# Ranks two turns later, classes in eight operations, and fifteen tiles ahead of the edges in a gated graph layer with paged experts

## The chip, the cores and the metric

One NeuronCore of a Trainium2 chip runs the whole program. The metric is the device time in microseconds (us); the time given is the median of three runs. One further run was recorded by the hardware profiler. Its engines are TensorE (PE; PEld is its weight load), VectorE (DVE), ScalarE (ACT), GpSimd (POOL) and SyncE (SP), which here only issues DMAs.

## What is computed

10,000 rows of 512 floats (79 tiles of 128 rows, padded), 5,000 edges (40 tiles of 128), and eight experts, all in float32:

```python
xn    = layernorm(x)
trans = xn @ w2 + b2
gate  = sigmoid(xn @ w3 + b3)
agg   = segment_sum((xn @ w1)[dst] * edge_weight[:, None], src, 10000)
x     = x + trans + gate * (relu(agg + b1) - trans)
g     = layernorm(x) @ Wg                       # 8 logits per row
w     = softmax(top_2(g))                       # two experts per row
y     = sum over the two of  w_e * (silu(xm @ W[e]) * (xm @ V[e])) @ W2[e],  xm = layernorm(x)
out   = x + y
```

## The kernel before, in words

Every product is made from three float32r matmuls: each operand is split into a high part (ScalarE copies it, rounding) and a low part (VectorE subtracts). A product of one 128x512 tile with one 512x512 weight is 12 matmuls, 3 for each of 4 chunks of the contraction (`product`). Each tile has a gate product (with `w3`) and a trans product (with `w2`), together 24.

The program has five stages, written out by hand on each engine's queue; engines meet through counting semaphores, and each queue runs in its written order.

- **Start.** `w3` and `w2` are loaded, their column means are taken (VectorE sums the chunks in `chunks_added`, TensorE spreads the mean with `column_means`), subtracted (`centred`), and split (`weight_hi`, `weight_lo`). SP loads tiles two ahead (`load_tile`).
- **Tiles ahead.** The first `FIRST` = 9 tiles are computed. For such a "lead" tile GpSimd forms `keep * trans + x_in` (`base_of`), and SP stores this and the gate to `lead_rows` in HBM (`store_lead`, 512 KB). Beside it SP writes `b1` over the 20 MB of `agg` in 20 pieces of 1 MB (`fill`), one for each tile ahead and the rest in one row behind them; the slot table is blanked later (L470).
- **Edges.** 40 edge tiles; each is gathered by GpSimd (`gather`), normalised, summed with equal sources (`sums`), multiplied with `w1` (`messages`), and added to `agg` by an indirect DMA (`add_edges`). GpSimd waits for all of `filled` before the first addition. Half a lead tile is computed with each edge tile, so LEADS = FIRST + 20 = 29.
- **Turns.** One new tile each (50 of them), with its two products. In turn i VectorE mixes the tile of turn i-1 and, in 29 of the turns, a lead tile read back from HBM (`mix`; order and turns stand in the table `mixes`). GpSimd finishes the row block x1 (`x1_of`), SP stores it. TensorE transposes x1 a turn later (`x1_transpose`) and makes its logits (`logits`). VectorE finds the best two experts two turns behind (`best_of`). Every four tiles are a group g: `closed_in(i)` names the groups whose last tile is mixed in turn i. Two turns behind that VectorE gives each row its class, one of the 28 pairs of experts (`classes`), GpSimd counts the members (`count_members`, four additions in a chain), and TensorE ranks the rows (`ranks`, three matmuls). A turn later `slots_of` (VectorE) and `put_slots` (GpSimd, four indirect DMAs) put each row's number and weights into its slot. The expert weights are loaded, centred and split in between.
- **Pages.** After a tail (class sizes, the pages' table, a gather of the slots) each of 106 pages of 128 rows with the same pair of experts is gathered, computed and added to the output.

The order on TensorE's queue in a turn is what the change touches first (L1447 to L1450):

```python
                for b in mixed_in(i - 1):
                    logits(b)
                for g in closed_in(i - 2):
                    ranks(g)
```

and on GpSimd's (L696 to L706): `x1_of`, `put_slots` for `closed_in(i - 3)`, `b_rstd_of` for `closed_in(i - 1)` (the row scale of the second layernorm), `count_members` for `closed_in(i - 2)`, `a_rstd_of(t + 2)` (the scale of the first), `base_of(t)`. Behind the turns GpSimd clears the page buffers (L710 to L715).

## Time and profile before

| | |
|---|---|
| median of 3 runs | 1256.01 us (1255.41 to 1258.58) |
| the profiled execution | 1262.11 us |
| its span, first to last instruction | 1260.4 us |
| PE busy | 1123.4 us (89%) |
| DVE busy | 915.1 us (73%) |
| POOL busy | 891.6 us (71%) |
| ACT busy | 614.3 us (49%) |
| mean granted clock of PE | 0.939 of full |
| HBM traffic | 180 GB/s over the span |

Busy is the time in which at least one instruction of the engine runs; in the page it stands as a share of the span. The 40 slices of the page show how busy each engine is over time and the clock that PE was granted. An instruction's idle time is the time its engine stood still just before it, with the work that released it behind the arrow. All times of the trace are from the one profiled execution, 6.1 us above the median of the runs.

### The profile page before, as it was taken

The page shows a single profiled execution, that of the slowest core. Times are in us where ns is not written, and L with a number is a line of the kernel's source. Part 1 is how long each engine was busy: PE and PEld are TensorE (multiplying, and loading weights), DVE is VectorE, ACT ScalarE, POOL GpSimd, SP SyncE. Part 2 cuts the span into 40 slices and gives each one's busy share as a digit, 9 for nine tenths or more (in the row PEclk, how much of TensorE's full clock was granted, in tenths as well). Part 3 has the DMA queues.
Part 4 walks back from the last instruction along what each step waited for, and adds up shares of the span by engine and source line. Part 5 has one row for each costly group of instructions (what it writes and reads, how often), then busy time and mean ns, then how long its engine had stood idle before and what let it go on. Part 6 is the DMA issues. An engine that isn't in the chain of part 4 may idle for free. (4 is left out here: it accounts for less than half of the span.)

```text
span 1260.4 us, 23588 instructions
## 1 busy us (share of the span) xinstructions
PE 1123.4 (89%) x6486; PEld 967.8 (77%) x6486; DVE 915.1 (73%) x2187; ACT 614.3 (49%) x1527; POOL 891.6 (71%) x1013
## 2 busy tenths in 40 slices
PE   4786899999996999879999899981899999999997
PEld 3675777877775777768778787771799999999996
DVE  5583678888873987878788787871577777777775
ACT  3232333333332564556555565550466666666664
POOL 3862666776764678777778878885577777778775
PEclk9887899999998999979899998885899999999999
DMA  9899776776766667665656757530477778787620
GB/s 316 331 348 363 185 156 147 162 177 159 154 140 192 228 183 209 188 193 179 178 191 188 211 169 226 174 97 7 104 134 135 141 131 142 135 137 140 101 35 1
DMA packets 113596, 213.98 MB, mean 170 GB/s; under 512 B 21131, under 2 KB 26251, under 8 KB 113473
## 3 DMA queue, kind: packets, MB, share of 16 engines
q1 hardware_dynamic: 77792, 149.66, 37.2%
q0 software_dynamic: 35680, 62.81, 28.4%
q8 instruction: 61, 1.00, 0.3%
q14 instruction: 63, 0.51, 0.1%
HBM read 126.65 MB, written 99.91 MB: 180 GB/s over the span
## 5 line engine op out<-in xcount | busy, mean ns | idle before, releaser
L1343 PE MATMUL bank<-w_hi,xT_hi 128*128 128x512 f32 x632 | 269.3, 426 | 18.4 <-DVE gate_in L1003 11.9
L1343 PE MATMUL bank<-w_lo,xT_hi 128*128 128x512 f32 x632 | 258.0, 408 | 0.0
L1343 PE MATMUL bank<-w_hi,xT_lo 128*128 128x512 f32 x632 | 258.0, 408 | 0.0
L1496 PE MATMUL bank<-wV_parts,pageT_hi 128*128 x848 | 212.5, 341 | 1.8 <-DVE pageT_lo L948 1.8
L743 POOL DMA_INDIRECT out_rows<-page_out,row_of x106 | 169.3, 1597 | 63.1 <-issue 45.6
L1498 PE MATMUL bank<-wV_parts,pageT_lo 128*128 x848 | 189.6, 224 | 0.0
L1498 PEld LDWEIGHTS bank<-wV_parts,pageT_lo 128*128 128x128 f32 x848 | 164.1, 193 | 0.0
L1496 PEld LDWEIGHTS bank<-wV_parts,pageT_hi 128*128 128x128 f32 x848 | 161.5, 190 | 2.3 <-issue 2.2
L1343 PEld LDWEIGHTS bank<-w_hi,xT_hi 128*128 128x128 f32 x632 | 126.1, 200 | 47.3 <-DVE gate_in L1003 13.6
L1343 PEld LDWEIGHTS bank<-w_hi,xT_lo 128*128 128x128 f32 x632 | 125.7, 199 | 29.0
L1343 PEld LDWEIGHTS bank<-w_lo,xT_hi 128*128 128x128 f32 x632 | 126.3, 200 | 24.5 <-issue 0.5
L731 POOL DMA_INDIRECT page_x<-out_rows,row_of x106 | 112.3, 1059 | 41.5 <-issue 30.3
L587 POOL DMA_INDIRECT agg<-messages_out,target x40 | 65.3, 1634 | 87.9 <-DVE target L1112 42.6
L688 POOL DMA_INDIRECT slots<-meta,slot_i x79 | 89.7, 1136 | 35.6 <-issue 17.7
L541 POOL TENSOR_TENSOR a_rs<-a_ve,minus_half 128x1 f32<-128x1 f32 x79 | 57.1, 723 | 66.8 <-ACT a_ve L774 43.4
L948 DVE TENSOR_TENSOR xT_lo<-xT_in,xT_hi 128x512 fp32r<-128x512 f32 x79 | 77.9, 986 | 33.1 <-ACT xT_hi L768 32.9
L1303 DVE TENSOR_TENSOR z<-bank,z_low 128x256 f32<-128x256 f32 x106 | 45.0, 424 | 77.4 <-ACT z_low L908 77.4
L1514 PE MATMUL bank<-wO_hi,hT 128*128 x212 | 92.8, 438 | 0.1
L783 ACT ACTIVATE base_gate<-gate_in 128x512 f32<-128x512 f32 x79 | 49.7, 629 | 77.2 <-DVE gate_in L1003 76.9
L859 ACT ACTIVATE x1T<-bank 128x512 f32<-128x512 f32 x79 | 44.0, 596 | 88.3 <-PE bank L1348 88.2
L1418 PEld LDWEIGHTS bank<-wg_c,x1T 128*128 128x128 f32 x632 | 80.2, 196 | 7.3 <-ACT x1T L859 3.4
L1514 PE MATMUL bank<-wO_lo,hT 128*128 x212 | 83.8, 395 | 0.0
(182 smaller groups left out, 2800.9 us busy)
## 6 DMA issues: line engine op xcount, KB each, us to landing
agg<-b_all SPq DMA_DIRECT2D x20, 1024.0 KB, 6.2
xT_in<-in_xT SPq DMA_DIRECT2D x79, 256.0 KB, 3.3
x_in<-in_x SPq DMA_DIRECT2D x79, 256.0 KB, 3.1
agg_in<-agg SPq DMA_DIRECT2D x79, 256.0 KB, 4.3
out_rows<-x SPq DMA_DIRECT2D x79, 256.0 KB, 5.9
lead_rows<-base_gate SPq DMA_DIRECT2D x29, 512.0 KB, 4.1
lead_in<-lead_rows SPq DMA_DIRECT2D x29, 512.0 KB, 5.9
slots<-page_meta SPq DMA_DIRECT2D x1, 4480.0 KB, 25.6
```

The costliest lines, as they stand in the source:

```text
L541: nc.gpsimd.tensor_tensor(a_rs[t % 2][:, :], a_ve[t % 2][:, :], minus_half[:, 0:1], ALU.pow).then_inc(a_rstd, 1)
L587: pool.indirect_dma_start(out=agg, out_offset=bass.IndirectOffsetOnAxis(ap=target[:, k:k + 1], axis=0), in_=edge_msg[k % EDGE_SLOTS], in_o ...
L688: pool.indirect_dma_start(out=slots, out_offset=bass.IndirectOffsetOnAxis(ap=slot_i[:, q, j:j + 1], axis=0), in_=meta[:, q, j, :], in_offs ...
L731: pool.indirect_dma_start(out=page_x[s % PAGE_RING][:, :], out_offset=None, in_=out, in_offset=bass.IndirectOffsetOnAxis(ap=row_of[:, s:s ...
L743: pool.indirect_dma_start(out=out, out_offset=bass.IndirectOffsetOnAxis(ap=row_of[:, s:s + 1], axis=0), in_=page_out[s % 3][:, :], in_offs ...
L783: nc.scalar.activation(base_gate[t % 4][:, 1, :], gate_in[t % 2][:, :], ACT.Sigmoid).then_inc(gate_rdy, 1)
L948: nc.vector.tensor_tensor(out, whole, f32(high), ALU.subtract).then_inc(done, 1)
L1343: last = nc.tensor.matmul(ps, a[:, c, :], b[:, c, :], start=n == 0, stop=n == len(terms) - 1)
L1418: last = nc.tensor.matmul(p_lg[b % 2][:, 0:NE], x1T[b % 2][:, c, :], wg_c[:, c, :], start=c == 0, stop=c == C - 1)
L1496: nc.tensor.matmul(out_hi_lo, hi[:, c, :], weights[:, bass.ds(pair[e] * 2 * P, 2 * P)], start=c == 0, stop=False)
L1498: done = nc.tensor.matmul(out_hi_lo[:, 0:P], lo[:, c, :], weights[:, bass.ds(pair[e] * 2 * P, P)], start=False, stop=c == C - 1)
L1514: done = nc.tensor.matmul(p_y[s % 2][:, :], hT[s % 2][:, e, :], wOp[b][:, bass.ds(pair[e], 1), :].rearrange("p a d -> p (a d)"), start=n = ...
```

## The change

- `FIRST` goes from 9 to 15: 15 tiles ahead of the edges, LEADS 35, 44 turns. `X1_RING` goes from 6 buffers to 5; `trans` gets 3 instead of 2.
- A tile is mixed two turns behind its products instead of one; the last turn takes two.
- The ranks' matmuls and the slots come at `closed_in(i - 4)` (the matmuls at `closed_in(i - 2)` before, the slots at `i - 3`), and TensorE makes them between the gate product and the trans product. The counts have three sets.
- `classes` finds the pair by minimum and maximum of the two indices: 8 operations instead of 10.
- Page buffers are cleared by VectorE, 7 in turn 20 and 3 behind the turns, instead of by GpSimd behind the turns.
- `w3` and `w2` are centred and split chunk by chunk, and the products of tile 0 follow chunk by chunk.

```diff
-FIRST = 9
-X1_RING = 6
+FIRST = 15
+X1_RING = 5
+EARLY_PAGES = 7
...
-        if i > 0:
+        if i > 1:
+            now.append(LEADS + i - 2)
+        if i == TURNS:
             now.append(LEADS + i - 1)
...
-        earlier_of = sb("earlier_of", [P, 2, GROUP, NCLS], F32R)
+        earlier_of = sb("earlier_of", [P, 3, GROUP, NCLS], F32R)
...
-        trans = [sb(f"trans{i}", [P, D], F32, dense) for i in range(2)]
+        trans = [sb(f"trans{i}", [P, D], F32, dense) for i in range(3)]
...
+        BLANK_IN = 20
+        LAST_TURN = TURNS + 5
...
                 pool.wait_ge(member_rdy, g + 1)
-                after(pool, rank_ps, g)
+                after(pool, rank_ps, g - 1)
...
-                for g in closed_in(i - 3):
+                for g in closed_in(i - 4):
                     put_slots(g)
...
-            pool.wait_ge(w_lo, WOB + 1)
-            nc.gpsimd.memset(page_meta[:, :], 0.0).then_inc(blank_rdy, 1)
-            for i in range(PAGE_RING):
-                nc.gpsimd.memset(page_x[i][:, :], 0.0).then_inc(blank_rdy, 1)
...
+            def chunk_centre(w, c):
+                nc.vector.tensor_tensor(stage[STAGED[w]][:, c, :], stage[STAGED[w]][:, c, :], p_sumT[w][:, :],
+                                        ALU.subtract).then_inc(chunk_centred, 1)
...
+            def chunks_split(w):
+                dve.wait_ge(w_mean, CENTRED.index(w) + 1)
+                chunk_centre(w, 0)
+                for c in range(1, C):
+                    chunk_centre(w, c)
+                    chunk_low(w, c - 1)
+                chunk_low(w, C - 1)
...
             chunks_added(W3)
-            centred(W3)
+            xT_low(0)
+            chunks_split(W3)
+            chunks_added(W2)
             a_moments_of(0)
-            chunks_added(W2)
-            weight_lo(W3)
-            xT_low(0)
-            centred(W2)
+            chunks_split(W2)
...
-                nc.vector.tensor_copy(best_f[:, 0:n, :], best_i[:, q, 0:n, 0:2]).then_inc(best_f_rdy, 1)
+                first, second = best_i[:, q, 0:n, 0], best_i[:, q, 0:n, 1]
+                nc.vector.tensor_tensor(lower[:, 0:n], first, second, ALU.min).then_inc(pair_sorted, 1)
+                nc.vector.tensor_tensor(higher[:, 0:n], first, second, ALU.max).then_inc(pair_sorted, 1)
+                nc.vector.tensor_tensor(lo_first[:, 0:n], first, second, ALU.is_lt).then_inc(lo_first_rdy, 1)
...
+                nc.vector.scalar_tensor_tensor(code[:, 0:n], lower[:, 0:n], float(NE), higher[:, 0:n],
                                                ALU.mult, ALU.add).then_inc(code_rdy, 1)
-                nc.vector.scalar_tensor_tensor(code[:, 1, 0:n], best_f[:, 0:n, 1], float(NE), best_f[:, 0:n, 0],
-                                               ALU.mult, ALU.add).then_inc(code_rdy, 1)
-                for i, to in enumerate((first_is_lo, first_is_hi)):
...
-                nc.vector.tensor_tensor(member[:, q, 0:n, :], first_is_lo[:, 0:n, :], first_is_hi[:, 0:n, :],
-                                        ALU.add).then_inc(member_rdy, 1)
-                nc.vector.tensor_reduce(lo_first[:, 0:n], first_is_lo[:, 0:n, :], AXIS.X, ALU.add).then_inc(lo_first_rdy, 1)
+                nc.vector.tensor_tensor(member[:, q, 0:n, :], codes[:, :].unsqueeze(1).to_broadcast(wide),
+                                        code[:, 0:n].unsqueeze(2).to_broadcast(wide),
+                                        ALU.is_equal).then_inc(member_rdy, 1)
...
-                for g in closed_in(i - 3):
+                for g in closed_in(i - 4):
                     slots_of(g)
...
+                if i == BLANK_IN:
+                    wait_parts(dve, WOB)
+                    nc.vector.memset(page_meta[:, :], 0.0).then_inc(blank_rdy, 1)
+                    for p in range(EARLY_PAGES):
+                        nc.vector.memset(page_x[p][:, :], 0.0).then_inc(blank_rdy, 1)
...
+            for p in range(EARLY_PAGES, PAGE_RING):
+                nc.vector.memset(page_x[p][:, :], 0.0).then_inc(blank_rdy, 1)
...
+                for g in closed_in(i - 4):
+                    ranks(g)
                 for b in mixed_in(i - 1):
                     x1_transpose(b)
                 if t < TILES:
                     trans_product(t)
                 for b in mixed_in(i - 1):
                     logits(b)
-                for g in closed_in(i - 2):
-                    ranks(g)
```

How the order of the instructions moves shows in two places. TensorE, a turn of the middle in which a group is ranked, before: w_hi, w_lo and xT are the operands of a product, `wg_c,x1T` the logits, `member`, `slot` and `earlier_of` the three rank matmuls.

```order
L1343 MATMUL bank<-w_hi,xT_lo 128x512
L1418 MATMUL bank<-wg_c,x1T 128x8 x8
L1428 MATMUL bank<-member,behind_r 128x112
L1429 MATMUL bank<-slot,ones 128x112
L1431 MATMUL bank<-earlier_of,ones 128x112
L1343 MATMUL bank<-w_hi,xT_hi 128x512
L1343 MATMUL bank<-w_lo,xT_hi 128x512
```

TensorE, such a turn of the changed kernel:

```order
L1376 MATMUL bank<-w_lo,xT_hi 128x512
L1376 MATMUL bank<-w_hi,xT_lo 128x512
L1466 MATMUL bank<-member,behind_r 128x112
L1467 MATMUL bank<-slot,ones 128x112
L1469 MATMUL bank<-earlier_of,ones 128x112
L1381 MATMUL bank<-ident,x_1 128x128 x4
L1376 MATMUL bank<-w_hi,xT_hi 128x512
```

The rank matmuls moved from the end of a turn, behind the logits, to the middle of one two turns later, ahead of the transposes of x1.

GpSimd, two successive turns of the middle before: `x` are the x1 additions, `slots` the four indirect DMAs of `put_slots`, `b_ssq` and the two behind it `b_rstd_of`, `earlier_of` the counts.

```order
L655 TENSOR_TENSOR x_2<-x_2,base_gate 128x512
L688 DMA slots<-meta,slot_i 286720x4 x4
L662 TENSOR_SCALAR meta<-b_ssq 128x4
L664 COPY meta<-ids 128x4
L666 TENSOR_TENSOR meta<-meta,minus_half 128x4
L541 TENSOR_TENSOR a_rs<-a_ve,minus_half 128x1
L564 TENSOR_TENSOR base_gate<-trans,x_in 128x512
L655 TENSOR_TENSOR x_3<-x_3,lead_in 128x512
L655 TENSOR_TENSOR x_4<-x_4,base_gate 128x512
L676 TENSOR_TENSOR earlier_of<-earlier_of,member 128x28 x4
```

GpSimd, a turn of the changed kernel:

```order
L667 TENSOR_TENSOR x_3<-x_3,lead_in 128x512
L667 TENSOR_TENSOR x_4<-x_4,base_gate 128x512
L700 DMA slots<-meta,slot_i 286720x4 x4
L688 TENSOR_TENSOR earlier_of<-earlier_of,member 128x28 x4
L553 TENSOR_TENSOR a_rs<-a_ve,minus_half 128x1
L576 TENSOR_TENSOR base_gate<-trans,x_in 128x512
```

The slots of one group and the counts of the next now often stand in the same turn, the counts behind the slots; before they stood in different ones.

## Rows read from the trace of the kernel before

**Rows 1.** The page: two engines' busy time, and PE's granted clock in 40 slices.

```profile
PE 1123.4 (89%) x6486; PEld 967.8 (77%) x6486; DVE 915.1 (73%) x2187; ACT 614.3 (49%) x1527; POOL 891.6 (71%) x1013
PEclk9887899999998999979899998885899999999999
```

**Rows 2.** Busy time by stage: stretch and its length, busy us (instructions), PE clock, DMA, GB/s.

```profile
19.40:87.60 68.20, 56.37 (x228) 45.28 (x228) 46.12 (x89) 23.04 (x45) 49.37 (x203) 0.94 0.94 343
87.60:140.60 53.00, 37.97 (x160) 31.31 (x161) 23.41 (x68) 12.63 (x23) 17.30 (x18) 0.82 0.92 306
140.60:367.40 226.80, 216.03 (x1043) 176.59 (x1044) 188.26 (x473) 84.56 (x163) 157.71 (x144) 0.99 0.70 159
...
394.80:841.30 446.50, 410.35 (x2146) 347.11 (x2147) 361.53 (x843) 250.18 (x730) 343.63 (x371) 0.93 0.63 194
841.30:888.90 47.60, 14.22 (x67) 11.26 (x66) 12.49 (x59) 6.90 (x23) 29.42 (x44) 0.52 0.12 33
```

**Rows 3.** Waits of PE in the turns: us in total, times, longest.

```profile
PE bank L1431 <- POOL earlier_of L676: 20.4, 16, 4.9
PE bank L1428 <- DVE member L1215: 11.9, 7, 3.3
PE bank L1343 <- DVE gate_in L1003: 9.5, 2, 7.0
```

**Rows 4.** Timeline of PE behind one rank wait: start, us, instruction.

```profile
650.96 0.32 PE L1431 MATMUL bank<-earlier_of,ones 128*128 128x112 f32 x1 [1.48 <-POOL earlier_of L676]
...
651.65 0.39 PE L1343 MATMUL bank<-w_hi,xT_lo 128*128 128x512 f32 x1
651.88 0.40 PE L1343 MATMUL bank<-w_hi,xT_hi 128*128 128x512 f32 x1
...
652.90 0.63 PE L1343 MATMUL bank<-w_hi,xT_hi 128*128 128x512 f32 x1
653.33 0.63 PE L1343 MATMUL bank<-w_lo,xT_hi 128*128 128x512 f32 x1
```

**Rows 5.** Groups of POOL in the turns: busy us, mean ns, idle before.

```profile
L688 POOL DMA_INDIRECT slots<-meta,slot_i x71 | 81.8, 1152 | 30.8 <-issue 15.9 <-DVE slot_i L1237 14.6 <-ACT a_ve L774 0.3
...
L564 POOL TENSOR_TENSOR base_gate<-trans,x_in 128x512 f32<-128x512 f32 x49 | 69.0, 1408 | 0.0
...
L541 POOL TENSOR_TENSOR a_rs<-a_ve,minus_half 128x1 f32<-128x1 f32 x48 | 31.4, 654 | 46.9 <-ACT a_ve L774 23.5 <-DVE trans L1013 23.2
```

**Rows 6.** Timeline of SP: the last eight fills, and the blanking of the slots.

```profile
77.65 25.37 SPq L419 DMA_DIRECT2D agg<-b_all  x8
...
107.00 1.20 SPq L470 DMA_DIRECT2D slots<-page_meta  x1
```

**Rows 7.** Timeline of POOL at the first edges: idle time in brackets.

```profile
109.05 0.99 POOL L547 DMA_INDIRECT edge_x<-in_x,dst_i  x1 [18.10 <-issue]
...
121.70 1.59 POOL L587 DMA_INDIRECT agg<-messages_out,target  x1 [7.90 <-DMA agg<-messages_out,target]
...
133.32 1.58 POOL L587 DMA_INDIRECT agg<-messages_out,target  x1 [8.20 <-DMA agg<-messages_out,target]
```

**Rows 8.** Timeline of the tail: POOL's clearing of page buffers, and the gather behind it.

```profile
863.81 4.74 POOL L712 MEMSET page_x<- 128x512 f32 x10
...
869.96 1.69 POOL L720 DMA_INDIRECT page_meta<-slots,page_i  x1 [1.14 <-issue]
```

**Rows 9.** Timeline of the start: tile 0's first matmul on PE.

```profile
19.40 0.77 PE L1343 MATMUL bank<-w_hi,xT_hi 128*128 128x512 f32 x1 [0.82 <-DVE xT_lo L948]
```

**Rows 10.** One group of DVE in the turns: the second half of a mix.

```profile
L1183 DVE TENSOR_TENSOR x<-x,base_gate 128x512 f32<-128x512 f32 x50 | 48.1, 962 | 5.6 <-DVE x L1179 0.5
```

**Rows 11.** Two of these on DVE's timeline, and the landing of x1 stores in the turns.

```profile
617.44 0.69 DVE L1183 TENSOR_TENSOR x<-x,base_gate 128x512 f32<-128x512 f32 x1
...
634.84 1.60 DVE L1183 TENSOR_TENSOR x<-x,base_gate 128x512 f32<-128x512 f32 x1
...
DMA to landing us min/median/max: 2.0/5.9/9.7
```

More of the change, by code:

```diff
@@ L568, in base_of @@
                 pool.wait_ge(trans_sb, t + 1)
[L569 removed]
+                nc.gpsimd.tensor_tensor(keep[t % 2][:, :], keep[t % 2][:, :], trans[t % 3][:, :],
                                         ALU.mult).then_inc(kept, 1)
@@ L762, in weight_hi, with chunks_hi @@
                 nc.scalar.activation(w_parts[w][0][:, :, :], stage[STAGED[w]][:, :, :], ACT.Copy).then_inc(w_hi, 1)
+            def chunks_hi(w):
+                for c in range(C):
+                    act_e.wait_ge(chunk_centred, C * w + c + 1)
+                    nc.scalar.activation(w_parts[w][0][:, c, :], stage[STAGED[w]][:, c, :], ACT.Copy).then_inc(chunk_hi, 1)
             def xT_high(t):
@@ L1064, in _ @@
                                       p_setup[0:NCLS, (i + 1) * P:(i + 1) * P + 1]).then_inc(setup_done, 1)
-            ahead(6)
+            for t in range(6, FIRST - 2):
+                ahead(t)
             def e_stats_of(k):
@@ L1430, in ranks @@
                 after(pe, counted, g * GROUP + n - 1)
-                nc.tensor.matmul(ps, ones[:, :], earlier_of[:, q, 0:n, :], start=False, stop=True).then_inc(rank_ps, 1)
+                nc.tensor.matmul(ps, ones[:, :], earlier_of[:, g % 3, 0:n, :], start=False, stop=True).then_inc(rank_ps, 1)
             pe.wait_ge(msg_sb, EDGE_TILES)
```

103 lines of the change are left out of this document (55 added, 48 removed).

## The prediction

> **What bounds the kernel now.** I read the page first. TensorE is busy for 1123.4 of 1260.4 us, VectorE for 915.1, GpSimd for 891.6, and TensorE's clock dips in the slices of the first edges and all through the turns [rows 1]. The times by stage say where its time is lost [rows 2]; the stretches begin at tile 0's first matmul (19.4), at the sums of edge tile 1 (87.6) and of edge tile 6 (140.6), at turn 1 (394.8), behind the last product (841.3) and with the pages (888.9). It is 15 us in the first five edge tiles (53.0 us with 38.0 busy), hardly any in the rest of the edges, 36 us in the turns (446.5 with 410.4 busy), 33 us in the tail. The pages behind it are full, and nothing in them changes.
>
> The waits of the turns [rows 3] name the cause: 32.3 us of the 36 are two of the three rank matmuls, which wait for the counts of GpSimd (20.4) and the classes of VectorE (11.9). They stand at the end of a turn, just when these are made. A wait costs more than its own length: behind one of 1.48 us the matmuls first follow each other by 0.23 us, then by 0.43, so the clock has fallen from 2.4 to 1.2 GHz [rows 4]. The granted clock of the turns is 0.93 [rows 2], so some 14% of 446.5 us, 62 us, went by at half speed; about 20 of them were idle, and the other 42 did the work of 21. So the waits cost 36 + 21 = 57 us.
>
> **The turns.** Count from turn 1, which begins at 394.8, to the last product at 841.3: 446.5 us for 49 turns, 9.11 each. After the change there are 43 such turns. Two floors:
> - TensorE: 446.5 - 57 = 389, less six turns' products (6 x 24 x 0.228 = 33), less one mixed tile (about 1): 355 us, 8.3 a turn.
> - GpSimd: busy 343.6 [rows 2] and held 15.9 between its slot DMAs [rows 5], 359.5 in all, 7.34 a turn. Six turns less take off 6 x (1.408 + 0.654) = 12.4 [rows 5], and the stretch ends some three slot DMAs and one x1 addition earlier in its work, about 5: 342 us, 7.95 a turn.
>
> As each turn now mixes 1.8 tiles instead of 1.6, the two floors lie within 4% of each other, and GpSimd's slots (4 x 1.45) and counts often stand in one turn. The ranks themselves get two turns of slack, so I take all their waits as gone; what is late next is x1 on GpSimd, behind that row of slots. Classes lose two operations a group, on VectorE at 7.38 us of 9.11, and count for nothing: the ranks no longer wait for them. Clearing seven page buffers on VectorE in turn 20 may hold TensorE once for 2 or 3 us (ten take 4.74 on GpSimd [rows 8]). Between TensorE's floor of 355 and a case below of 400 I take **370**, nearer the floor, because GpSimd's waits in the turns are mostly for work that came later than it was needed (46.9 us before `a_rs` [rows 5]) and fill up by themselves when its queue is longer. That is **-76.5 us**.
>
> Five x1 buffers instead of six I cost at nothing. SP issues a store in the turn behind its mix, so within 8.6 us of it, it lands in 5.9 (at most 9.7 [rows 11]), and the buffer is wanted two turns on, 17.2 us. With 5.9 there are 2.7 us left; with 9.7 VectorE would wait 1.1, so the cover is thin.
>
> **Tiles ahead.** Six more tiles cost 6 x 24 x 0.228 = 33 us by TensorE. By DMA each moves 256 + 256 KB in, 512 KB out, and brings its 1 MB fill: 2.1 MB at 343 GB/s [rows 2] is 6.1 us, 37 in all. I take **+36**. But the six fills are not new. Before, eight of them stood in one row behind the tiles, 25.4 us of SP's queue [rows 6], GpSimd stood 18.1 us for them [rows 7], and 53.0 us went by for five edge tiles that later take 6.9 each (226.8 us for nearly 33 [rows 2]): 18.5 us of excess. Now two fills are left at that point. The waits of 7.9 and 8.2 us for the first additions [rows 7], under the blanking of the slots [rows 6], stay. The bounds are 4 and 15 us of the 18.5 given back; I take **-9**. The rest of the edges and the stop before the turns stay as they are.
>
> **Start and tail.** Chunk by chunk, tile 0 could start before 19.4 [rows 9], but the mean of `w2` stands ahead of it on TensorE's queue and VectorE now comes to it after all of `w3`'s split: some 1 us later for the gate product, 1 us less between it and the trans product. I take -0.5, with 2 us to either side. In the tail the clearing (about 5 us [rows 8]) leaves the way to the slots' gather, which then waits for the last slots to land: -4. Two tiles instead of one are mixed behind the last product, and one more group's slots: +3.
>
> **Sum:** -76.5 + 36 - 9 - 0.5 - 4 + 3 = -51 us. The profiled execution took 1262.1 us, so 1211; the median of the runs is 6.1 us lower, so **1205 us**.
>
> **Rivals.**
> - *TensorE at its floor.* 355 us in the turns, and 14 us given back at the edges: -91.5 + 36 - 14 - 1.5 = -71, 1185 us. For it: beside the ranks' waits TensorE has only that at the entry into turn 1, 7.0 us and one more [rows 3]. Against it: GpSimd only 4% below.
> - *VectorE held by GpSimd.* The second half of a mix takes 0.69 us or 1.60, and 0.962 in the mean [rows 10, 11]: three in ten are held by an addition on GpSimd. Held every time, three such operations a turn cost 3 x 0.64 = 1.9 us more, 7.38 + 1.9 = 9.3 us a turn, 400 in all: -46.5 + 25.5 = -21, 1235 us. Against it: GpSimd's share of a turn rises only from 80% to some 92%. The Trainium skill ("SBUF — State Buffer", section "SBUF: two separate sides") has the rule behind it: the port pair that the two engines share is locked for a whole instruction, and the other engine blocks fully. By that rule a fuller GpSimd queue goes straight into VectorE's time, also where TensorE waits for neither; the trace agrees in kind, with 1.60 us against 0.69.
> - *The waits only move.* TensorE loses the same 57 us, now before the transposes of x1: 446.5 - 34 = 412: -34.5 + 25.5 = -9, 1247 us.
> - *Slower: GpSimd becomes the bound and keeps its waits.* Its other idle time in the turns is 446.5 - 359.5 = 87 us, 1.77 a turn. It would keep these if they lie in a chain (mix, x1, slots, counts, `a_rs`, the next gate). Then a turn takes 7.95 + 1.77 = 9.7 us, and with counts behind slots in the same turn perhaps 10.0: 430 us, -16.5 + 25.5 = +9, 1265 us. It decides from 9.8 us a turn, where 43 turns eat the 25.5 us that the other parts cost. Against it: `a_rs` is asked for two turns ahead, and GpSimd's waits for new members must shrink, as slots now stand ahead of the counts.
>
> **How the numbers follow.** Forecast 0.60 (1205, itself 1192 to 1222), TensorE's floor 0.12, VectorE held 0.13, waits move 0.09, slower 0.06. A measurement of this kernel tells about 0.3%, 4 us, from no change. Faster: 0.60 + 0.12 + 0.13 and 0.05 of the waits that move, 0.90; within 0.3%: the other 0.04; slower: 0.06. The range 1184 to 1240 takes in the floor and the held VectorE and leaves out 0.15 above and a little below.
>
> **What would show it.** Turns: the waits on `earlier_of` and `member` gone from TensorE's list, the clock of the stretch at 0.97 or more, 8.6 us a turn, GpSimd above 90% busy with less than 25 us before `a_rs`. If x1 appears as TensorE's releaser with more than 20 us, the waits moved. Edges: the sums of edge tile 1 some 36 us later than 87.6, GpSimd's stop for the fills at 6 us instead of 18.1, its two stops for additions still there. Tail: no clearing on GpSimd's timeline, the gather within 3 us of the last slot DMA. If the stores' landing shows as a wait of the mixes, the sixth buffer was needed. The prediction is wrong if the turns take more than 400 us or the six tiles ahead more than 42.

## The result, and the profile after

The changed kernel takes 1237.91 us (median of 4 runs, 1234.67 to 1239.26); the kernel before, in the same comparison, 1257.17 us (1255.41 to 1258.58). The ratio is 0.9844, 95% interval 0.9819 to 0.9868: 19 us faster. The forecast was 1205 us, 51 us faster. The direction and the range hold; of the gain, less than half came. One execution of the kernel e8 below took some 26 us longer than its others, and is left out of its ratio.

The stages, taken the same way in both traces: from the first sums or product of a stage to the next (the turns from turn 1's first matmul to the end of the last product, so 445.0 us before; the prediction's 446.5 ended a little later).

| stage | before | after | change | predicted |
|---|---|---|---|---|
| start (tile 0's first matmul) | 19.4 | 19.1 | -0.3 | -0.5 |
| tiles ahead, to the sums of edge tile 1 | 68.2 | 102.6 | +34.4 | +36 |
| edges 1 to 6 | 53.0 | 38.8 | -14.2 | -9 |
| edges 6 to 39 | 229.8 | 228.9 | -0.9 | 0 |
| edges 39 to turn 1 | 24.4 | 24.3 | -0.1 | 0 |
| turns (49, then 43) | 445.0 | 398.4 | -46.6 | -76.5 |
| tail, to the first page product | 49.1 | 53.8 | +4.7 | -1 |
| pages, to the end of the span | 371.5 | 370.7 | -0.8 | 0 |

In sum 23.8 us, the difference of the two profiled spans (1260.4 and 1236.6); the medians differ by 19.3. Each stage time is from one execution. How far two such times can be told apart shows in the stage ahead of the edges, which is the same code in the nine kernels of this document that have the changed start and 15 tiles: it took 99.7 to 102.9 us. A difference of 3 us in one stage therefore says little. One row misses by much: the turns by 30 us. The tail misses by 6, the edges by 5 the other way.

Two lines of the page after, and behind them the times by stage, to be read beside [rows 1, 2]: the edges 1 to 6, the turns, the tail (us, busy of PE, PEld, DVE, ACT, POOL with their instructions, PE clock, DMA, GB/s).

```profile
PE 1118.9 (90%) x6486; PEld 963.2 (78%) x6486; DVE 908.2 (73%) x2165; ACT 618.3 (50%) x1539; POOL 902.1 (73%) x1007
PEclk9899989999999898989999999965899999999999
```

```profile
121.80:160.50 38.70, 35.19 (x160) 29.27 (x160) 23.20 (x68) 12.53 (x23) 17.18 (x18) 0.90 0.84 261
413.70:813.60 399.90, 371.58 (x1986) 311.39 (x1987) 333.64 (x768) 236.78 (x695) 322.90 (x349) 0.95 0.68 214
813.60:865.90 52.30, 18.93 (x82) 15.34 (x81) 17.93 (x69) 12.04 (x39) 33.37 (x42) 0.51 0.15 44
```

There are six turns fewer, but a turn now takes 9.27 us, against 9.1 before. The clock of the turns rose only from 0.93 to 0.95. GpSimd's work is what was forecast: 322.9 busy and 16.3 between its slot DMAs, 339 us against 342. But it stands in a stretch of 400 us and not of 370, so GpSimd is at 85% there and not above 90%. It is not full, and neither is VectorE (83%).

The waits of the turns after, PE's to be read beside [rows 3]: us in total, times, longest.

```profile
PE bank L1376 <- DVE gate_in L1029: 13.5, 5, 6.9
PE bank L1376 <- DVE trans L1039: 13.1, 9, 3.6
PE bank L1381 <- POOL x L667: 5.8, 8, 1.0
...
DVE xT_lo L958 <- ACT xT_hi L778: 38.9, 22, 3.6
DVE x L1204 <- DMA out_rows<-x: 0.3, 1, 0.3
...
ACT deviations L856 <- POOL x L667: 47.5, 18, 4.4
...
POOL a_rs L553 <- ACT a_ve L784: 34.4, 18, 4.2
POOL a_rs L553 <- DVE trans L1039: 12.5, 4, 6.2
```

TensorE waits for ranks no more: `earlier_of` and `member` are gone from its list, as predicted. It waits more for VectorE instead, which is late to free the banks (`gate_in` 13.5 us against 9.5 before, `trans` 13.1 where there was no such wait in the list before; one wait of some 7 us for `gate_in`, at the entry into turn 1, stands in both). VectorE's own largest wait is new in size: 38.9 us for `xT_hi`, the high part of the next tile, which ScalarE makes (20.2 before). ScalarE waits 47.5 us for x1, and GpSimd waits 34.4 for ScalarE's `a_ve` and 12.5 for `trans`. This last pair is 46.9 us in sum, the same as before [rows 5]. It was forecast to fill up by itself. It did not.

The same thing in the timeline, one turn of the middle (start, us, engine, instruction, idle before), with rows of GpSimd, ScalarE and VectorE.

```profile
576.10 1.73 POOL L667 TENSOR_TENSOR x<-x,base_gate 128x512 f32<-128x512 f32 x1
...
578.12 0.63 ACT L856 ACTIVATE deviations<-x 128x512 f32<-128x512 f32 x1
...
579.17 0.73 ACT L863 ACTIVATE deviations<-x,b_mean 128x512 f32<-128x512 f32 x1
...
580.10 0.62 ACT L778 ACTIVATE xT_hi<-xT_in 128x512 fp32r<-128x512 f32 x1
...
580.76 1.79 DVE L958 TENSOR_TENSOR xT_lo<-xT_in,xT_hi 128x512 fp32r<-128x512 f32 x1 [1.59 <-ACT xT_hi L778]
...
586.82 2.28 DVE L958 TENSOR_TENSOR wO_lo<-stage,wO_hi 128x2048 fp32r<-128x2048 f32 x1
586.84 0.72 ACT L863 ACTIVATE deviations<-x,b_mean 128x512 f32<-128x512 f32 x1
587.47 0.19 ACT L863 ACTIVATION_READ_ACCUMULATOR deviations<-x,b_mean 128x1 f32 x1
...
589.81 0.18 DVE L1018 BATCH_NORM_AGGREGATE a_mv<-a_st 128x2 f32<-128x6 f32 x1
...
590.09 0.20 ACT L784 ACTIVATE a_ve<-a_mv 128x1 f32<-128x1 f32 x1 [2.43 <-DVE a_mv L1018]
...
590.74 0.63 ACT L778 ACTIVATE xT_hi<-xT_in 128x512 fp32r<-128x512 f32 x1
```

ScalarE's queue holds, in this order: the next tile's `xT_high`, the gate, the moments of x1 (`b_moments_of`, which waits for GpSimd's addition), then `a_variance` of the tile after next (which waits for VectorE's `a_mv`), and only then the next `xT_high`. GpSimd's x1 addition ends at 577.83, the moments of this x1 follow from 578.12 on, and `xT_hi` runs behind them at 580.10, though it needs none of it; VectorE has by then stood 1.59 us for it, and starts `xT_lo` at 580.76. VectorE's next mix stands behind this `xT_lo` on its queue, and the next x1 addition waits for the mix. So x1, the moments, the variance, the high part, the low part and the next mix make a ring over GpSimd, ScalarE and VectorE, though no data go from one tile to the next in it. The second `xT_hi`, at 590.74, shows the other way to be late: it stands behind `a_ve`, which had waited 2.43 us for VectorE's `a_mv`. That one was late for a reason outside the ring, a split of expert weights of 2.28 us (`wO_lo`) ahead of it on VectorE's queue. Of such waits of `a_ve` for `a_mv` there are 16.6 us in the turns, against the 47.5 us for x1.

The tail after, on GpSimd, to be read beside [rows 8].

```profile
832.93 0.20 POOL L674 TENSOR_SCALAR meta<-b_ssq 128x3 f32<-128x3 f32 x1 [1.25 <-DMA slots<-meta,slot_i]
...
835.58 0.88 POOL L688 TENSOR_TENSOR earlier_of<-earlier_of,member 128x28 fp32r<-128x28 f32 x3 [0.17 <-POOL earlier_of L688]
837.01 1.07 POOL L700 DMA_INDIRECT slots<-meta,slot_i  x1 [0.54 <-DVE slot_i L1260]
...
844.71 0.96 POOL L700 DMA_INDIRECT slots<-meta,slot_i  x1 [0.30 <-issue]
847.86 1.67 POOL L725 DMA_INDIRECT page_meta<-slots,page_i  x1 [2.19 <-issue]
```

The clearing has left the way, and the gather is issued 2.2 us behind the last slot DMA's end. But now seven slot DMAs stand in one row from 837.01, those of the last two groups, where before the last group's three stood alone. The last slot DMA ends 33.5 us behind the last product, 23.5 before, and that is what the tail lost: +9.9 us. Of these, 3.5 lie ahead of the end of the last x1 addition (12.2 us behind the last product, 8.7 before) and 6.4 between it and the end of the slots. The gather comes 2.2 us behind them instead of 6.6: -4.4. What follows the gather is 0.8 us shorter. At the edges, GpSimd's stop of 18.1 us for the fills [rows 7] is gone altogether: its queue has no wait over 1.4 us between 116 us and the first addition, and its waits before the first, second and third addition are 3.37, 9.29 and 6.83 us (0.30, 7.90 and 8.20 before). The second was for a landing before; now the first two are for ScalarE's `messages_out`, and only the third is for a landing.

```profile
116.17 1.05 POOL L559 DMA_INDIRECT edge_x<-in_x,dst_i  x1 [0.18 <-issue]
...
130.22 1.65 POOL L599 DMA_INDIRECT agg<-messages_out,target  x1 [3.37 <-ACT messages_out L822]
...
142.98 1.59 POOL L599 DMA_INDIRECT agg<-messages_out,target  x1 [9.29 <-ACT messages_out L822]
```

### The profile page after: what moved, and what is told of

Its sections match the earlier page's. It is cut to its first block and busy times, and to the rows that moved or that the text cites. A ratio compares the mean times of both kernels' runs of the same rounds, so it can differ in the third digit from the quotient of the medians.

```text
span 1236.6 us, 23609 instructions
## 1 busy us (share of the span) xinstructions
PE 1118.9 (90%) x6486; PEld 963.2 (78%) x6486; DVE 908.2 (73%) x2165; ACT 618.3 (50%) x1539; POOL 902.1 (73%) x1007
## 5 line engine op out<-in xcount | busy, mean ns | idle before, releaser
L1376 PE MATMUL bank<-w_hi,xT_hi 128*128 128x512 f32 x624 | 262.4, 421 | 34.0 <-DVE gate_in L1029 17.3
L1376 PE MATMUL bank<-w_hi,xT_lo 128*128 128x512 f32 x624 | 252.6, 405 | 0.0
L1376 PE MATMUL bank<-w_lo,xT_hi 128*128 128x512 f32 x624 | 251.2, 403 | 0.0
L748 POOL DMA_INDIRECT out_rows<-page_out,row_of x106 | 169.9, 1603 | 53.4 <-issue 35.6
L1376 PEld LDWEIGHTS bank<-w_hi,xT_hi 128*128 128x128 f32 x624 | 122.7, 197 | 63.1 <-DVE gate_in L1029 19.4
L736 POOL DMA_INDIRECT page_x<-out_rows,row_of x106 | 120.6, 1137 | 40.7 <-issue 30.6
L1376 PEld LDWEIGHTS bank<-w_hi,xT_lo 128*128 128x128 f32 x624 | 121.9, 195 | 27.9
L1376 PEld LDWEIGHTS bank<-w_lo,xT_hi 128*128 128x128 f32 x624 | 122.9, 197 | 24.6 <-issue 0.8
L700 POOL DMA_INDIRECT slots<-meta,slot_i x79 | 85.6, 1084 | 26.0 <-issue 19.0
L553 POOL TENSOR_TENSOR a_rs<-a_ve,minus_half 128x1 f32<-128x1 f32 x79 | 50.2, 635 | 70.1 <-ACT a_ve L784 57.7
L1456 PE MATMUL bank<-wg_c,x1T 128*128 128x8 f32 x632 | 78.2, 258 | 4.9 <-ACT x1T L869 4.9
## 6 DMA issues: line engine op xcount, KB each, us to landing
slots<-page_meta SPq DMA_DIRECT2D x1, 4480.0 KB, 24.3
```

Source lines behind the costliest of these rows:

```text
L553: nc.gpsimd.tensor_tensor(a_rs[t % 2][:, :], a_ve[t % 2][:, :], minus_half[:, 0:1], ALU.pow).then_inc(a_rstd, 1)
L700: pool.indirect_dma_start(out=slots, out_offset=bass.IndirectOffsetOnAxis(ap=slot_i[:, q, j:j + 1], axis=0), in_=meta[:, q, j, :], in_offs ...
L736: pool.indirect_dma_start(out=page_x[s % PAGE_RING][:, :], out_offset=None, in_=out, in_offset=bass.IndirectOffsetOnAxis(ap=row_of[:, s:s ...
L748: pool.indirect_dma_start(out=out, out_offset=bass.IndirectOffsetOnAxis(ap=row_of[:, s:s + 1], axis=0), in_=page_out[s % 3][:, :], in_offs ...
L1376: last = nc.tensor.matmul(ps, a[:, c, :], b[:, c, :], start=n == 0, stop=n == len(terms) - 1)
L1456: last = nc.tensor.matmul(p_lg[b % 2][:, 0:NE], x1T[b % 2][:, c, :], wg_c[:, c, :], start=c == 0, stop=c == C - 1)
```

## The experiments

Theory: the turns are set by the ring over ScalarE just read, in which late work of one tile stands ahead of ready work of the next. Rivals: VectorE is slow because GpSimd's additions hold it (the prediction's own rival); six tiles ahead simply aren't worth what they cost; the mixes come too late. The table has all kernels. Each was compared with the kernel before on the same chip, where that took 1257.2 to 1259.6 us; kernels measured on different chips are best compared by their ratios. There is one execution only where there is no interval, and e4, e5 and e14 leave sums out, so they don't compute the result. "a_rs" is all of GpSimd's waits before `a_rs`, "xT" VectorE's wait for `xT_hi`, both in the turns; of e14's 11.9, 8.3 are for its own clearings to end.

| kernel | us | ratio (95%) | turns | per turn | DVE busy | clock | a_rs | xT | tail |
|---|---|---|---|---|---|---|---|---|---|
| before | 1257.2 | 1 | 445.0 | 9.08 | 360.2 | .93 | 46.7 | 20.2 | 49.1 |
| changed | 1237.9 | .984 (.982-.987) | 398.4 | 9.27 | 333.6 | .95 | 46.9 | 38.9 | 53.8 |
| e1 | 1251.4 | .995 (.993-.997) | 421.5 | 9.80 | 364.2 | .91 | 36.5 | 10.8 | 47.1 |
| e9 | 1247.6 | .991 (.989-.993) | 432.9 | 8.84 | 360.3 | .97 | 55.8 | 40.9 | 50.2 |
| e2 | 1240.3 | .985 (.979-.990) | 425.1 | 8.68 | 350.0 | .96 | 56.7 | 41.4 | 49.3 |
| e8 | 1231.6 | .978 (.976-.981) | 400.8 | 9.32 | 337.5 | .96 | 42.6 | 35.6 | 48.1 |
| e3 | 1219.8 | .968 (.964-.973) | 383.7 | 8.92 | 343.0 | .98 | 40.3 | 0 | 54.6 |
| e7 | 1260.0 | 1.000 (.999-1.002) | 447.8 | 9.14 | 354.2 | .93 | 56.8 | 0 | 48.5 |
| e11 | 1213.4 | .964 (.961-.968) | 375.9 | 8.74 | 342.0 | .97 | 1.1 | 0 | 52.5 |
| e12 | 1206.9 | .960 (.957-.963) | 374.9 | 8.72 | 342.5 | .98 | 0 | 0 | 49.5 |
| e10 | 1224.3 | .974 (.970-.977) | 387.4 | 9.01 | 329.0 | .98 | 36.2 | 0 | 53.8 |
| e6 | 1223.1 | .972 (.969-.975) | 408.1 | 8.33 | 352.0 | .98 | 49.5 | 0 | 48.8 |
| e15 | 1216.9 | .965 (.962-.968) | 401.6 | 8.20 | 355.6 | .98 | 1.0 | 0 | 46.8 |
| e4 | 1280.1 | one run | 411.9 | 9.58 | 269.4 | .94 | 39.6 | 103.7 | 55.8 |
| e5 | 1230.0 | one run | 393.8 | 9.16 | 273.0 | .96 | 48.7 | 0 | 54.2 |
| e14 | 1189.6 | one run | 354.6 | 8.25 | 274.8 | .99 | 11.9 | 0 | 47.6 |

**The parts of the change alone.** e1 is the kernel before with only the tiles ahead:

```diff
-FIRST = 9
+FIRST = 15
```

> The kernel before with FIRST = 15 alone (15 tiles ahead, 44 turns; ranks, classes, mixing, rings and clearing as before). It tells whether the tiles moved ahead are worth anything by themselves. Theory A (GpSimd, ScalarE and VectorE wait for each other in the turns, and fewer turns with 1.8 instead of 1.6 mixes each are dearer ones): the six turns save little more than the six tiles cost, turn 9.8 to 10.0 us, total 1245 to 1255. Theory B (the turn's length is TensorE's products plus the waits for ranks, which stay 0.66 us a turn): turns of 9.3 us, 43 of them 400 us instead of 446, less 24 us net for the tiles and edges, so total about 1235.

1251.4 us. The edges 1 to 6 take 37.7 us, and a turn rises to 9.80 us: the fuller turns keep the waits for the ranks (20.3 us for `member`, 16.9 for `earlier_of`). Alone, this part gives 0.5%, as Theory A had it. e9 is the kernel before with only the late ranks:

```diff
-                for g in closed_in(i - 3):
+                for g in closed_in(i - 4):
                     put_slots(g)
...
+                for g in closed_in(i - 4):
+                    ranks(g)
                 for b in mixed_in(i - 1):
                     x1_transpose(b)
```

> The kernel before, with the ranks alone moved: rank matmuls and slots two turns later than the classes, between the products, three sets of counts; FIRST = 9, mixes one turn behind, old classes, rings and clearing. Theory A: TensorE's waits of 32.3 us for counts and classes go and about half comes back as waits for biases and x1: turns 425 to 430 us instead of 445, total 1238 to 1245, so the other parts of the change are worth little together. Rival (the lag of the mixes and the shorter classes are needed as well): total 1248 or more.

1247.6 us, between the two windows of the expectation, with the turns just above theirs; the turns give 12.1 us (432.9), the clock goes to 0.97. Of the 12.1 us, 8.7 are busy time of TensorE (408.9 to 400.1), which the clock gave back, and only 3.4 are idle time. The 32.3 us of waits for the ranks are gone, and in their place stand these (PE's waits in its turns):

```profile
PE bank L1348 <- POOL x L655: 16.1, 18, 2.6
PE bank L1343 <- DVE gate_in L1003: 11.0, 6, 7.4
PE bank L1343 <- DVE trans L1013: 10.5, 10, 2.0
```

So of the 57 us that the prediction put on these waits, moving the ranks gives back 12 by itself: the next waits in line were close behind. e2 takes the tiles ahead out of the changed kernel (`FIRST = 9`):

> The changed kernel with FIRST = 9 (9 tiles ahead, 50 turns; everything else changed). Theory A: the late ranks and mixes give the turns back nearly all of the 32 us of rank waits, but waits of VectorE for ScalarE's xT_hi and GpSimd's hold on VectorE give some of it back: 49 turns of 8.8 us, 431 instead of 446.5, total about 1240. Theory B (late ranks alone are enough, the rest was mixes per turn): 49 turns of 8.2 us, 402 us, total about 1210.

1240.3 us, ratio 0.985 against 0.984 for the changed kernel, as Theory A had it: six tiles ahead are worth next to nothing there. e8 mixes one turn behind again:

```diff
-        if i > 1:
-            now.append(LEADS + i - 2)
-        if i == TURNS:
+        if i > 0:
```

> The changed kernel with the mixes one turn behind their products, as before, instead of two; all else changed. Theory M (mixing two turns behind is what sends ScalarE's moments and GpSimd's additions into the beginning of the next turn, and VectorE's wait for xT_hi grows by it): the wait falls from 38.9 to about 20 us, total 1220 to 1228. Rival (the lag costs nothing in the turns, and saves TensorE the waits for x1): total 1238 to 1248, with more than 10 us of TensorE's waits for x1; the tail is 3 us shorter in both.

1231.6 us, 6 less than the changed kernel, with intervals that don't meet. Neither theory of the expectation came: the wait for `xT_hi` stays (35.6 us), and TensorE waits for x1 8.6 us. The turns don't shorten (400.8); the tail does, from 53.8 to 48.1. The second turn of delay for the mixes costs in the tail, and buys at most the 2.4 us between the two times of the turns, which is within what two executions differ by.

**The ring over ScalarE.** e3 only moves ScalarE's `xT_high` one place, behind the gate and ahead of the moments, for the tile that the next turn wants:

```diff
+            xT_high(LEADS + 1)
             for i in range(LAST_TURN):
...
-                if t < TILES:
-                    xT_high(t + 1)
...
                 if t < TILES:
                     gates(t)
+                    xT_high(t + 2)
```

> The changed kernel, with ScalarE's high part of the next tile made behind the gate's sigmoid and ahead of the moments of x1, instead of behind them at the start of the next turn. In the changed kernel VectorE stands 38.9 us in the turns for this high part, and ScalarE stands 47.5 us for x1 ahead of it. Theory C (this wait is on the way that sets the turn): most of the 38.9 us go, turns of 8.6 us instead of 9.3, total about 1210. Theory P (the port that VectorE shares with GpSimd, and GpSimd's own work, set the turn): the wait goes, VectorE then stands for something else, total 1233 to 1240.

1219.8 us: 18 us for one instruction's place, of which the turns show 14.7. The wait for `xT_hi` is gone, as both theories had it. The time lies between them, nearer to Theory C: a turn takes 8.92 us, not 8.6. GpSimd's waits before `a_rs` fell little, to 40.3. e11 takes the other half of the ring away, too: the variance of a tile goes to the start of ScalarE's next turn, and `a_rs` right behind the x1 addition on GpSimd, also a turn later:

```diff
                 for b in mixed_in(i):
                     x1_of(b)
+                if 0 < i and t < TILES:
+                    a_rstd_of(t + 1)
...
+                if 0 < i and t < TILES:
+                    a_variance(t + 1)
```

> e3 with the second way over ScalarE cut as well: the variance of a tile is taken at the start of the turn behind its moments instead of behind the moments of x1, and GpSimd's a_rs a place earlier in its queue, both a turn closer to their use. In e3 GpSimd still stood 33.9 us for that variance, and in e5, where GpSimd read nothing, 42.5 us, with the turns at 394 us. Theory L (a loop: x1 on GpSimd, its moments on ScalarE, the variance, a_rs and base on GpSimd, the next x1; it sets the turn once xT_hi is out of it): GpSimd's wait before a_rs falls below 12 us, the turns to 368 to 374 us from 384, total 1204 to 1212. Rival (VectorE, 343 of 384 us busy, is the bound by now): turns 380 us or more, total 1216 or more.

1213.4 us, the turns 375.9. GpSimd's waits in its turns, after the ones between slot DMAs:

```profile
POOL base_gate L576 <- DVE trans L1040: 12.6, 9, 3.0
POOL x L667 <- DVE x L1209: 7.6, 12, 0.6
POOL base_gate L576 <- DMA lead_in<-lead_rows: 6.6, 1, 6.6
...
POOL a_rs L553 <- ACT a_ve L785: 1.1, 1, 1.1
```

The wait that the forecast wanted gone takes two reorderings to go. Together they give 22.5 us in the turns: 398.4 against 370 forecast, 375.9 with both. The waits before `a_rs` fell below 12 us as Theory L had it, and the turns are far from the rival's 380 or more, but turns and time lie 2 us and 1 us above Theory L's windows. The step from e3 to e11 is the less sure of the two: their ratios' intervals overlap (0.964 to 0.973, and 0.961 to 0.968), and the 7.8 us of the turns are from one execution each.

e7 makes e3's move in the kernel before:

> The kernel before, with ScalarE's high part made behind the sigmoid as in e3 and nothing else. Its VectorE stood 20.2 us for xT_hi in the turns, and TensorE 32.3 us for the ranks. Theory C as it stands (the way over ScalarE is long only where mixes come late and turns are full): it gives 0 to 5 us, total 1252 to 1259, since the ranks' waits stay. Rival (it is the rank waits that come from the late VectorE): 15 us or more, total below 1244.

1260.0 us, ratio 1.000 (0.999 to 1.002). The same move is worth 18 us in one kernel and nothing in the other: before, the ranks' waits come last (27.0 and 5.8 us here, 32.8 in sum as against 32.3) and take up whatever ScalarE gives.

e12 is e11 with the mixes one turn behind, as in e8:

> e11 with the mixes one turn behind instead of two. With the order of the changed kernel one turn was 6 us better than two (e8: tail 48.1 instead of 53.8 us, turns 400.8 against 398.4). If that is the tail alone, it adds up: 6 us below e11. If the second turn of slack pays once the ways over ScalarE are cut, e12 is as fast as e11 or slower, with TensorE's waits for x1 above 10 us.

1206.9 us, ratio 0.960 (0.957 to 0.963): the fastest version that computes everything, 31 us faster than the changed kernel and 50 faster than the one before. The two add up: 6.5 us less than e11. The stages put 3.0 of it in the tail and 1.0 in the turns, and the rest lies within the spread of the other stages.

**VectorE held by GpSimd.** e4 takes from GpSimd what reads SBUF beside VectorE, its two large additions of the turns, and gives it clearings that were meant to be of like length:

```diff
-                nc.gpsimd.tensor_tensor(x1[b % X1_RING][:, :], x1[b % X1_RING][:, :], rest, ALU.add).then_inc(x1_rdy, 1)
+                cleared(x1_rdy)
...
+            def cleared(done):
+                for part in range(3):
...
+                    nc.gpsimd.memset(keep[n % 2][:, :], 0.0).then_inc(spent, 1)
```

> The changed kernel, with the x1 additions and the base additions of the turns on GpSimd each replaced by three clearings of 512 columns of a dead buffer, which take GpSimd about as long (3 x 0.47 = 1.4 us) but read nothing; the sum of trans and x_in is so left out of x1 in the turns, and lead tiles lack their base. Theory P (VectorE's two-input operations are held by GpSimd's additions): the means of xT_lo (1.24 us), of the two halves of a mix (0.96 and 0.93) and of the lead mix (0.90) fall to about 0.70, VectorE's busy time in the turns falls by some 45 us, the 43 turns take 365 to 375 us instead of 400, the profiled span about 1205. Theory Q (GpSimd's queue, not its port, sets the turn): the means fall the same way, but the turns stay at 390 to 400 us.

VectorE's busy time in the turns fell by 64 us, and the turns rose to 411.9. VectorE waited instead, 103.7 us for `xT_hi`; ScalarE stood 107.5 us for x1 behind the clearings. Neither theory came. But the stand-in isn't a clean one: where one follows another at once, a set of three clearings takes 1.70 us in the mean, as against 1.41 for an addition in the changed kernel, and 15 slot DMAs waited 14.2 us for a set to end. So e4 shows that VectorE's operations were held; it can't tell whether the ring ate the time freed or the longer set did. Some 27 us of e4's total are in its pages (398.3 us, against 370 to 372 in every other kernel), which this study didn't follow up. e5 has e3's order as well, and a shorter third clearing:

> e3 and e4 together: ScalarE's high part ahead of the moments, and GpSimd's additions of the turns replaced by clearings that read nothing (here 1216 columns in three, so some 1.5 us, as long as an addition). It leaves out the same sums as e4. In e4 VectorE's operations were no longer held (busy 269 us instead of 334), yet it stood 104 us for xT_hi, and the turns grew from 398 to 412 us. Theory C (the way over ScalarE ate what the free port gave): now the turns fall to 355 to 365 us, near what TensorE's own work takes, VectorE busy about 270. Theory Q (GpSimd's queue sets the turn in any case): 380 us or more, as in e3 (384).

393.8 us in the turns, no better than e3 (383.7), with VectorE at 273.0. The number is Theory Q's, but not its reason: GpSimd is busy 283.8 us, so it is not its full queue that sets the turn. TensorE waits 30.7 us for x1 (8.7 in e3), ScalarE 93.2, and the `a_rs` waits are 48.7. Half of the ring stands in e5, a set of clearings still takes 1.43 us where one follows another, against 1.33 for an addition in e3, and the slot DMAs' 14.2 us are there again; which of these kept the turns long isn't shown. e14 repeats it on e12, where the ring is gone:

> e12 with GpSimd's additions of the turns replaced by clearings of 1088 columns (about 1.3 us, as an addition takes when nothing holds it) that read nothing; it leaves out the same sums as e4 and e5. In e12 VectorE is busy 342 of 375 us of the turns and waits for little, and TensorE still stands 20 us in them for its biases. Theory P (what is left of the turns above TensorE's own 355 us is VectorE held by GpSimd's reads): VectorE busy 265 to 275 us, TensorE's waits for biases below 10 us, the turns 355 to 365 us. Theory Q (something else holds them, as in e5, where 31 us were TensorE's waits for x1): VectorE's busy time falls as much, the turns stay at 370 us or more.

The turns take 354.6 us against e12's 374.9, TensorE's clock is 0.99, and Theory P's numbers came: this is the floor of 355 that the prediction named. The waits of TensorE in the turns, first of e12, then of e14:

```profile
PE bank L1375 <- DVE gate_in L1028: 12.8, 5, 6.6
PE bank L1375 <- DVE trans L1038: 7.4, 4, 3.1
PE bank L1380 <- POOL x L665: 3.8, 5, 1.0
```

```profile
PE bank L1386 <- DVE gate_in L1039: 7.3, 2, 6.8
PE bank L1391 <- POOLq L578: 3.6, 3, 2.1
PE bank L1386 <- DVE trans L1049: 0.8, 1, 0.8
```

One rival stands beside Theory P. Where one follows another at once, a set of clearings takes 1.33 us in the mean and the addition that it stands for 1.43, which makes some 12 us over 118 of them on GpSimd's queue. The waits speak against it: those for x1, where a shorter queue of GpSimd would show, stay (3.8 and 3.6 us), those for VectorE fall from 20.2 to 8.1, of which 6.8 are the entry into turn 1, and in e12 VectorE itself waits 3.1 us for GpSimd's results. So the trace puts most of the 20.3 us down to held time of VectorE; no run keeps GpSimd's queue as long as it was, so how much isn't shown. The groups of VectorE in the turns, first of e12, then of e14 (busy us, mean ns, idle before):

```profile
L1203 DVE SCALAR_TENSOR_TENSOR x<-agg_in,trans 128x512 f32<-128x512 f32 x43 | 45.5, 1059 | 2.3 <-DMA out_rows<-x 1.2
L1207 DVE TENSOR_TENSOR x<-x,base_gate 128x512 f32<-128x512 f32 x43 | 43.2, 1005 | 4.8 <-DVE x L1203 0.5
L957 DVE TENSOR_TENSOR xT_lo<-xT_in,xT_hi 128x512 fp32r<-128x512 f32 x42 | 33.3, 793 | 0.0
...
L1028 DVE SCALAR_TENSOR_TENSOR gate_in<-bank,a_rs,b_all 128x512 f32<-128x512 f32 x43 | 31.9, 743 | 0.8 <-PE bank L1375 0.8
```

```profile
L1039 DVE SCALAR_TENSOR_TENSOR gate_in<-bank,a_rs,b_all 128x512 f32<-128x512 f32 x43 | 32.2, 749 | 26.9 <-PE bank L1386 26.9
L1218 DVE TENSOR_TENSOR x<-x,base_gate 128x512 f32<-128x512 f32 x43 | 29.8, 693 | 4.8 <-DVE x L1214 0.5
L1214 DVE SCALAR_TENSOR_TENSOR x<-agg_in,trans 128x512 f32<-128x512 f32 x43 | 29.6, 689 | 6.4 <-PE bank L1391 3.1 <-DMA out_rows<-x 1.8 <-DMA agg_in<-agg 0.3
L968 DVE TENSOR_TENSOR xT_lo<-xT_in,xT_hi 128x512 fp32r<-128x512 f32 x42 | 28.9, 688 | 0.0
```

The operations with two large SBUF inputs fall from 1059, 1005 and 793 ns to 689, 693 and 688; `gate_in`, which reads one from a bank of PSUM, stays at 743 and 749. The Trainium skill ("SBUF — State Buffer", section "SBUF: two separate sides") says it just so: a VectorE operation with two SBUF inputs contends for the shared port pair only against a GpSimd operation that reads SBUF. The trace agrees for these operations: beside clearings, which read nothing, they took 0.69 us. A clearing does hold another kind: the cast `slot_i`, with one input of 128x4, took 1.14 us at 536.42 in e14, to the end of a set of three clearings at 537.53, and 0.40 in the mean (0.66 in e12). In busy time the four large groups (with the mixes' lead part, 829 and 682 ns) make 39 of the 68 us between e12 and e14; most of the rest is in the small operations of the classes and slots, as `lo_first`, 128x4, with 459 ns and 158 in the mean.

```profile
536.42 1.14 DVE L1270 CAST slot_i<-slot_f 128x4 int32<-128x4 f32 x1
...
536.46 1.07 POOL L575 MEMSET keep<- 128x512 f32 x3
```

e10 tries to get out of the additions' way by order alone, with e3's kernel and the mixes behind `xT_low`:

```diff
-                for b in mixed_in(i):
-                    mix(b)
...
+                for b in mixed_in(i):
+                    mix(b)
```

> e3 with VectorE's mixes behind the next low part and the gate's bias instead of ahead of them. GpSimd's base addition runs right behind the trans bias, at the time of the first mix. Theory P (the held operations are on the way): the means of the mixes (0.91, 1.12 and 0.93 us) fall to 0.8, VectorE's busy time by 10 us, total 1208 to 1214. Rival: x1 comes 1.5 us later in each turn, and TensorE and ScalarE wait for it: total 1220 or more.

VectorE's busy time fell by 14 us, and the time didn't fall with it: 1224.3 us against 1219.8, ratios 0.974 and 0.968 with intervals that overlap, the turns 387.4 against 383.7. The rival came. TensorE waits more for `trans` (16.5 us against 10.8) and for x1 (9.7 against 8.7).

**The tiles ahead, once more.** e6 is e3, and e15 is e12, with `FIRST = 9`:

> e3 with FIRST = 9. In the changed kernel 9 or 15 tiles ahead came to nearly the same (1240 and 1238 us). If six tiles ahead are worth more once the turns are not held by ScalarE, e6 is 10 us or more slower than e3 (1230 or more); if the turns pay for fewer of them with more work each, e6 is within 5 us of e3's 1220.

> e12 with FIRST = 9. In the changed kernel six more tiles ahead gave 2 us, under e3's order 3. If six tiles fewer in the turns save only what they cost ahead, because a turn with 1.8 mixes is that much longer than one with 1.6, e15 is within 5 us of e12 (1207 to 1212), with turns of 8.1 us against 8.7. If the order of e12 lets a fuller turn run at TensorE's pace, e15 is slower by 10 us or more (1217 or more).

With nine tiles ahead e6 is 3.4 us slower than e3, within the 5 us of its second case, and e15 10.0 us slower than e12, at the edge of its second case (1216.9 against 1217 or more); its turns of 8.2 us are near the first. By the ratios, which take out the chip, it is 4 and 7 us. By stage six tiles ahead do nearly the same in both: in the changed kernel (against e2) +35.1 ahead of the edges, -13.5 at the edges 1 to 6, -26.7 in the turns, +4.5 in the tail; in e12 (against e15) +31.2, -14.7, -26.7 and +2.7. They were never worth much, since six turns fewer give 24 to 27 us and not the 34 that the prediction took off for their products and a mix: the turns that are left mix more. What is left over is a few us.

## Why the prediction was right in direction and wrong in size

- **What bounds it: right.** The ranks' waits left TensorE's list, and e7, which frees ScalarE and gains nothing, shows that they came last before. But the step "so the waits cost 57 us" counted all of it as gain. With the ranks alone moved (e9), 12.1 us came, 8.7 of them by the clock; x1, `gate_in` and `trans` took the rest.
- **The turns: the failed step**, -76.5 predicted, -46.6 measured. The floors took off 57 us for the ranks' waits and 34 for six turns, and 15 were given back for what was late next. The 57 was mis-sized, and the step from the floor to 370 left a wait out. Its reason was one sentence: "GpSimd's waits in the turns are mostly for work that came later than it was needed (46.9 us before `a_rs`) and fill up by themselves when its queue is longer." They stayed at 46.9 us. And VectorE's wait for `xT_hi`, 20.2 us before and 38.9 after, had no term at all. Taken apart by e2, the ranks two turns later and what goes with them gave 19.9 us of the 46.6 (445.0 to 425.1), where the floor had 57, and six turns fewer gave 26.7, where it had 34. A wait like that before `a_rs` need not fill up where its releaser depends on this engine. Here `a_ve` stands on ScalarE's queue behind the moments, which wait for GpSimd's own x1, so a longer GpSimd queue makes `a_ve` later, too. e3 and e11 take the two links out and give 14.7 us, with the wait for `xT_hi`, and 7.8 us, with that before `a_rs`: 22.5 of the 28 us between 398.4 and the 370 forecast. So the larger part is the wait that the prediction didn't price, and the smaller the one that it named. The turns ended 1.6 us under the 400 that it had set as its own sign of being wrong. Both floors were well sized: GpSimd 339 us of work against 342, TensorE 354.6, in e14, which leaves GpSimd's additions out, against 355.
- **Rival "VectorE held": its numbers came** (400 us in the turns, 1235), its mechanism only in part. Held time is real: 68 us of VectorE's busy time between e12 and e14, and most of the 20.3 us by which their turns differ. In the changed kernel VectorE stood idle for `xT_hi`, so that wait came ahead of it, and taking it out (e3) gave 14.7 us; that the turns didn't shorten in e4 isn't proof of it, as e4's clearings took longer than the additions. The rival predicted VectorE full at 9.3 us a turn; VectorE was busy 7.8 and idle for `xT_hi`, a wait that no rival priced.
- **Rivals "waits only move" and "slower".** TensorE waits for x1 5.8 us, not over 20, so the first did not come in its form. The fourth, GpSimd keeping its waits in a chain, described the mechanism best: the waits before `a_rs` were kept. Its price was too high, as it kept all 87 us of GpSimd's other idle time; 61 us were left (399.9 less 339), since those for `member` and `slot_i` fell from 28.4 to 6.5.
- **Tiles ahead: right**, +34.4 for +36. **Edges: right in kind**, -14.2 for -9, near the upper bound of 15: the stop for the fills went to nothing and not to 6 us, and its stops for the additions are still there. **Start: right**, -0.3 for -0.5.
- **Tail: wrong in sign**, +4.7 for -1. The clearing did leave the way. It was sized at -4 and gave -4.4. The mis-sized term is the other: "Two tiles instead of one are mixed behind the last product, and one more group's slots: +3" was +9.9. e8 and e12 put the mixes one turn back and get 5.7 and 3.0 us of it.
- **Five x1 buffers: right.** The landing of the stores holds the mixes 0.3 us in the turns, and 1.2 in e12, the fastest that computes everything.

What stays open: the pages of e4; what the shorter classes and VectorE's clearing are worth alone (e9 and e2 differ by them, by the mixes' delay, the ring sizes and the start, 7.8 us in the turns together); how much of the time between e12 and e14 is GpSimd's shorter queue; and whether the last 20 us of the turns can be had in a kernel that computes everything, which would need GpSimd's additions to go elsewhere. It wasn't tried.

## What to carry to other kernels

A wait on an engine off the critical path may not be slack if what releases it comes, over other queues, from that engine itself: before calling it slack, follow its releaser's queue two steps back, and ask what stands ahead of the releaser there. On an in-order queue, put ready work for the next tile ahead of work that waits for another engine; here two such places were worth 24 us, and the same move was worth nothing while another wait came last, so try it again after each bound is removed. When a wait of a bottleneck is removed, price the next one in its list, not the whole of the removed one.

## What the hardware showed that was not expected

- VectorE's operations with two SBUF inputs of 128x512 took 0.79 to 1.06 us in the mean beside GpSimd's additions (e12), and 0.68 to 0.69 beside its clearings (e14); those with one input from PSUM 0.74 to 0.75 in both. Over 43 turns these groups make 39 us of the 68 by which VectorE's busy time fell, from 343.
- A clearing of 128x512 on GpSimd takes some 0.5 us (ten in 4.74 us, [rows 8]). It doesn't hold VectorE's operations with two inputs, but it does hold the cast `slot_i`: 1.14 us at 536.42 in e14.
- VectorE's small operations are held for the rest of a large addition: `slot_i`, 128x4, took 1.16 us at 583.80 of the changed kernel, where a GpSimd addition of 1.29 us had started at 583.65, and 0.17 at 826.36, where none ran.
